# Attention and routing: a row's sends dealt out in three groups between GpSimd's two roots; joined table and first row's norm made in the last turn of the first expert stage

**Trace summary.** One profiled execution on the slowest core, in us unless ns is written; L12 is line 12 of the kernel. 1 busy time (PEld: TensorE's weight loads), 2 busy tenths in 40 slices (PEclk: granted clock), 3 DMA queues, 4 the chain that ended last, 5 costly groups with the idle time before them and its releaser, 6 DMA issues. The chain is left out here.

```text
span 3017.2 us, 54036 instructions
## 1 busy us (share of the span) xinstructions
PE 2788.4 (92%) x16944; PEld 2227.1 (74%) x16944; DVE 2329.6 (77%) x4122; ACT 1803.7 (60%) x3430; POOL 2187.5 (73%) x1437
## 2 busy tenths in 40 slices
PE   6999989989989899899985899999799997999998
PEld 3566656566656566656664899999799997999998
DVE  3999998989988999899997666666467776666665
ACT  4766776667657776677663555555356654555553
POOL 3888998898989889989996665656335557565654
PEclk8999999999999999999998899999899997999999
DMA  6122221122112211221125454545233344454542
GB/s 175 63 106 73 87 73 41 61 88 73 44 59 87 75 42 59 88 75 50 44 80 213 126 124 113 123 114 119 49 102 114 119 129 130 112 125 111 126 110 36
DMA packets 192666, 281.66 MB, mean 93 GB/s; under 512 B 35944, under 2 KB 164623, under 8 KB 184265
## 3 DMA queue, kind: packets, MB, share of 16 engines
q1 hardware_dynamic: 157128, 236.31, 24.0%
q0 software_dynamic: 35328, 42.76, 8.0%
HBM read 197.28 MB, written 94.72 MB: 97 GB/s over the span
## 5 line engine op out<-in xcount | busy, mean ns | idle before, releaser
L550 POOL TENSOR_TENSOR dbu<-du,bb 128x1024 f32<-128x1024 f32 x512 | 1196.3, 2362 | 28.8 <-DVE hs L703 25.5
L703 DVE TENSOR_TENSOR_SCAN hs<-da,dbu 128x1024 f32<-128x1024 f32 x512 | 1150.7, 2279 | 81.4 <-ACT da L638 40.1
L638 ACT ACTIVATE da<-delta 128x512 f32<-128x512 f32 x1024 | 566.4, 594 | 239.1 <-DVE hs L703 228.3
L808 PEld LDWEIGHTS yT<-ident,hs 128*128 128x128 f32 x4096 | 482.0, 146 | 150.7 <-issue 85.9
L808 PE MATMUL yT<-ident,hs 128*128 128x128 f32 x4096 | 541.7, 282 | 18.9 <-DVE hs L703 18.8
L1311 POOL TENSOR_TENSOR ffn_w_lo<-ffn_w,ffn_w_hi 128x512 fp32r<-128x512 f32 x240 | 324.0, 1380 | 93.1 <-ACT ffn_w_hi L1306 93.0
L1391 PE MATMUL ffn_ybank<-ffn_w_hi,ffn_hT_hi 128*128 128x256 f32 x1280 | 366.8, 287 | 0.6 <-DVE ffn_hT_lo L1379 0.6
L1393 PE MATMUL ffn_ybank<-ffn_w_hi,ffn_hT_lo 128*128 128x256 f32 x1280 | 360.8, 282 | 0.0
L1392 PE MATMUL ffn_ybank<-ffn_w_lo,ffn_hT_hi 128*128 128x256 f32 x1280 | 359.7, 281 | 0.0
L1357 PE MATMUL ffn_hbank<-ffn_rowsT_hi,ffn_w_hi 128*128 128x320 f32 x1024 | 339.0, 331 | 3.3 <-POOL ffn_w_lo L1311 3.3
L1368 ACT ACTIVATE ffn_hT_hi<-ffn_hbank,ffn_b 128x320 fp32r<-128x320 f32 x512 | 269.2, 526 | 113.0 <-PE ffn_hbank L1359 112.9
(11 more groups left out here) (254 smaller groups left out, 5016.0 us busy)
## 6 DMA issues: line engine op xcount, KB each, us to landing
bb<-b_rows SPq DMA_DIRECT2D x64, 1024.0 KB, 4.7
ffn_w<-L_ffn_W SPq DMA_DIRECT2D x60, 1024.0 KB, 6.1
slots<-empty SPq DMA_DIRECT2D x40, 530.0 KB, 8.7
empty<-slots SPq DMA_DIRECT2D x16, 662.5 KB, 4.8
ffn_rows<-slots SPq DMA_DIRECT2D x16, 662.5 KB, 4.9
xt<-L_attn_a_x SPq DMA_DIRECT2D x16, 512.0 KB, 4.0
x<-L_attn_a_x SPq DMA_DIRECT2D x16, 512.0 KB, 4.0
x_after_mamba<-x SPq DMA_DIRECT2D x16, 512.0 KB, 2.9
```

Source lines behind the costliest of these rows:

```text
L550: pool.tensor_tensor(dbu[:, s % DEEP], du[:, dt, :].unsqueeze(1).to_broadcast([P, SN, T]), bb[:, q * SN:(q + 1) * SN, :], ALU.mult).then_i ...
L638: ins = act.activation(da[:, s % 2, i, :], delta[:, par, dt, :], ACT.Exp, scale=-float(q * SN + i + 1))
L703: dve.tensor_tensor_scan(flat[0], flat[1], flat[2], 0.0, ALU.mult, ALU.add).then_inc(scanned.sem, 1)
L808: mm = pe.matmul(yT[:, j * P:(j + 1) * P], hs[:, s % DEEP, i, j * P:(j + 1) * P], k.ident[:], start=False, stop=(q == QS - 1 and i == SN - ...
```

**Old kernel.**

| what | us |
|---|---|
| median time of 3 runs | 3017.14 |
| time of the profiled execution | 3018.94 |
| its span | 3017.2 |
| TensorE busy | 2788.4 (92%) |
| VectorE busy | 2329.6 (77%) |
| GpSimd busy | 2187.5 (73%) |
| ScalarE busy | 1803.7 (60%) |
| TensorE busy in 2395 to 2415 us, in attention | 20.00 of 20 |
| TensorE busy in 2155 to 2175 us, granted clock 0.79 | 9.54 of 20 |
| TensorE busy in 2175 to 2195 us, granted clock 0.70 | 15.16 of 20 |

**Computes.**

```python
x = x + mamba(layernorm(x), ...)
x = x + ffn(layernorm(x), Wr, W1, b1, W2, b2)
x = x + attention(layernorm(x), w_q, w_k, w_v)
x = x + ffn(layernorm(x), Wr, W1, b1, W2, b2)
```

```python
q = jnp.einsum('btk,kd->btd', x, w_q)
k = jnp.einsum('btk,kd->btd', x, w_k)
v = jnp.einsum('btk,kd->btd', x, w_v)
scores = jnp.einsum('bqd,bkd->bqk', q, k) * gamma
scores = jnp.where(causal[None, :, :], scores, -jnp.inf)
a = jax.nn.softmax(scores, axis=-1)
y = jnp.einsum('bqt,btd->bqd', a, v)
```

**Patch.** It has two parts. In the attention block's GpSimd program, sends 5 and 6 of a row move from ahead of the root of the routed norm to behind it, where send 7 stands. And the work ahead of attention's first turn moves into the last turn of the first expert stage: turning and joining the weights on TensorE stands between parts 1 and 2 and between parts 2 and 3 of the second product, with its copies on ScalarE and VectorE; the first row's statistics, root and norm stand there too, with the root on GpSimd ahead of the last turn's adds. Tables, norm and the expert stage's result buffer get memory that lasts over both blocks. GpSimd's wait for the last add to land, at the end of the first expert stage, goes; SyncE waits for it in the attention block, ahead of its loads.

```diff
@@ experts, last turn of the first stage: TensorE, ScalarE, VectorE, GpSimd
+                    if nth == 1 and last(turn):
+                        weights_turned(pe)
+                        second_product(pe, turn, par, range(2, 3))
+                        weights_joined(pe)
+                        second_product(pe, turn, par, range(3, NR))
+                    else:
+                        second_product(pe, turn, par, range(2, NR))
...
+                    if nth == 1 and last(turn):
+                        weights_copied(act)
+                        second_part(act, turn, par, range(2, 3))
+                        weights_high(act)
+                        second_part(act, turn, par, range(3, 4))
+                        prompt_apply(act, k.att_norm, k.att_x[:, 0], k.att_xn, 0)
+                        second_part(act, turn, par, range(4, NR))
...
+                    if nth == 1 and last(turn):
+                        first_row_stats(dve)
+                        second_bias(dve, turn, par, range(2, 3))
+                        weights_low(dve)
+                        second_bias(dve, turn, par, range(3, NR))
...
+                    if nth == 1 and last(turn):
+                        prompt_rstd(pool, k.att_norm, 0)
                     add(pool, turn, par)
 
                 turns(pool, one_turn, 1)
-                pool.wait_ge(added.sem, added.at(TURNS - 1, 16 * NR))
+                if nth == 2:
+                    pool.wait_ge(added.sem, added.at(TURNS - 1, 16 * NR))
@@ attend: SyncE
+                sp.wait_ge(k.added1, 16 * NR * 2 * E)
@@ attend: GpSimd
                     if runs(turn - 4) and not is_last(turn - 4):
                         route_send(pool, r, turn - 4, 3, par)
                         route_send(pool, r, turn - 4, 4, par)
-                        route_send(pool, r, turn - 4, 5, par)
-                        route_send(pool, r, turn - 4, 6, par)
                     if runs(turn - 2):
                         prompt_rstd(pool, r.norm, turn - 2)
                     if runs(turn - 4) and not is_last(turn - 4):
+                        route_send(pool, r, turn - 4, 5, par)
+                        route_send(pool, r, turn - 4, 6, par)
                         route_send(pool, r, turn - 4, 7, par)
-                    if runs(turn):
+                    if runs(turn) and not is_first(turn):
                         prompt_rstd(pool, norm, turn)
@@ attend: ScalarE, VectorE, TensorE
-                weights_copied(act)
-
...
-                    if runs(turn):
+                    if runs(turn) and not is_first(turn):
                         take_norm(act, turn, par)
...
-                    if runs(turn):
+                    if runs(turn) and not is_first(turn):
                         take_stats(dve, turn, par)
...
-                weights_turned(pe)
-                weights_joined(pe)
-
```

More of the change, by code:

```diff
@@ L1201, in experts_phase, with sbr, semr @@
     if out is None:
+        k.att = ExitStack()
+        def sbr(n, shape, dt=F32):
+            return k.att.enter_context(nc.sbuf_tensor("a_" + n, shape, dt, side="right"))
+        def semr(n):
+            return k.att.enter_context(nc.semaphore("a_" + n))
+        k.att_y = sbr("y", [P, 2, NR, C])
+        k.att_xn, k.att_norm = sbr("xn", [P, NT, C]), PromptNorm(sbr, semr, k, "norm")
+        k.att_turned = [sbr(n, [P, NC, C]) for n in ("wqT", "wkT")]
+        k.att_tables = [sbr(n, [P, NC, C], F32R) for n in ("wqk_hi", "wqk_lo", "wv_hi", "wv_lo")]
+        k.w_turned, k.w_copied, k.w_joined = semr("w_turned"), semr("w_copied"), semr("w_joined")
+        k.w_hi, k.w_lo = semr("w_hi"), semr("w_lo")
+        k.added1 = semr("added1")
         experts(nc, k, w, name, k.slots1, k.x1.rearrange("b t c -> (b t) c"), 1)
@@ L1235, in experts @@
         hT_hi, hT_lo = (sb(n, [P, NH, ROWS], F32R) for n in ("hT_hi", "hT_lo"))
-        y = sb("y", [P, 2, NR, C])
+        y = k.att_y if nth == 1 else sb("y", [P, 2, NR, C])
         tbank = ctx.enter_context(nc.psum_tensor(name + "_tbank", [P, 2, 512], F32))
@@ L1243, in experts @@
         w_hi, w_lo = Count(sem("w_hi"), 2 * WP), Count(sem("w_lo"), 2 * WP, ahead=2)
-        added, y_free = Count(sem("added"), 16 * NR), Count(sem("y_free"), 1)
+        added, y_free = Count(k.added1 if nth == 1 else sem("added"), 16 * NR), Count(sem("y_free"), 1)
         part_ready, pool_held = Count(sem("part_ready"), 1), sem("pool_held")
@@ L1286, in load_attention, with weights_turned, weights_joined, weights_copied @@
                 sp.dma_start(raw, w[n].rearrange("(k p) n -> p k n", p=P)).then_inc(k.att_ld, 16)
+        q_bank, k_bank, qk_bank = (hbank[:, n, :] for n in range(3))
+        def weights_turned(pe):
+            pe.wait_ge(k.att_ld, 48)
+            for bank, tile in ((q_bank, k.att_raw[0]), (k_bank, k.att_raw[1])):
+                for m in range(NC):
+                    for c in range(NC):
+                        mm = pe.transpose(bank[:, m * C + c * P:m * C + (c + 1) * P], tile[:, c, m * P:(m + 1) * P], k.ident[:])
+                mm.then_inc(k.w_turned, 1)
+        def weights_joined(pe):
+            pe.wait_ge(k.w_copied, 2)
+            wqT, wkT = k.att_turned
+            for c in range(NC):
+                for m in range(NC):
+                    mm = pe.matmul(qk_bank[:, c * C:(c + 1) * C], wqT[:, m, c * P:(c + 1) * P], wkT[:, m, :],
+                                   start=(m == 0), stop=(m == NC - 1))
+            mm.then_inc(k.w_joined, 1)
+        def weights_copied(act):
+            for n, (dst, bank) in enumerate(zip(k.att_turned, (q_bank, k_bank))):
+                act.wait_ge(k.w_turned, n + 1)
+                act.activation(dst[:].rearrange("p m c -> p (m c)"), bank, ACT.Copy).then_inc(k.w_copied, 1)
+        def weights_high(act):
+            wqk_hi, wv_hi = k.att_tables[0], k.att_tables[2]
+            act.wait_ge(k.att_ld, 48)
+            act.activation(wv_hi[:], k.att_raw[2], ACT.Copy).then_inc(k.w_hi, 1)
+            act.wait_ge(k.w_joined, 1)
+            act.activation(wqk_hi[:].rearrange("p k c -> p (k c)"), qk_bank, ACT.Copy).then_inc(k.w_hi, 1)
+        def weights_low(dve):
+            wqk_hi, wqk_lo, wv_hi, wv_lo = k.att_tables
+            dve.wait_ge(k.w_hi, 2)
+            dve.tensor_tensor(wqk_lo[:].rearrange("p k c -> p (k c)"), qk_bank,
+                              wqk_hi[:].rearrange("p k c -> p (k c)").bitcast(F32), ALU.subtract).then_inc(k.w_lo, 1)
+            dve.tensor_tensor(wv_lo[:], k.att_raw[2], wv_hi[:].bitcast(F32), ALU.subtract).then_inc(k.w_lo, 1)
+        def first_row_stats(dve):
+            dve.wait_ge(k.att_x_ld, 32)
+            dve.sem_inc(dve_held, 1)
+            prompt_stats(dve, k.att_norm, k.att_x[:, 0], 0)
         def weight_piece(piece, par, first):
@@ L1483, in one_turn @@
                         turn_rows(pe, turn + 1, pair + par, 1 - par, range(TJ - 1, TJ))
-                    second_product(pe, turn, par, range(2, NR))
+                    if nth == 1 and last(turn):
[5 more added lines that the diff above has]
+                        second_product(pe, turn, par, range(2, NR))
                 turns(pe, one_turn)
@@ L1509, in one_turn @@
                         turned_high(act, turn + 1, range(TJ - 1, TJ))
-                    second_part(act, turn, par, range(2, NR))
+                    if nth == 1 and last(turn):
[5 more added lines that the diff above has]
+                        second_part(act, turn, par, range(4, NR))
+                    else:
+                        second_part(act, turn, par, range(2, NR))
                 turns(act, one_turn)
@@ L1529, in one_turn @@
                         turned_low(dve, turn + 1, range(TJ - 1, TJ))
-                    second_bias(dve, turn, par, range(2, NR))
+                    if nth == 1 and last(turn):
[3 more added lines that the diff above has]
+                        second_bias(dve, turn, par, range(3, NR))
+                    else:
+                        second_bias(dve, turn, par, range(2, NR))
                 turns(dve, one_turn)
@@ L1591, in runs, with is_first @@
     return not isinstance(row, int) or 0 <= row < B
+def is_first(row):
+    return isinstance(row, int) and row == 0
 def is_last(row):
@@ L1607, in attend @@
         BANKS = 8
-        wq, wk, wv = k.att_raw
-        wqT, wkT = (sb(n, [P, NC, C]) for n in ("wqT", "wkT"))
-        wqk_hi, wqk_lo, wv_hi, wv_lo = (sb(n, [P, NC, C], F32R) for n in ("wqk_hi", "wqk_lo", "wv_hi", "wv_lo"))
+        wqk_hi, wqk_lo, wv_hi, wv_lo = k.att_tables
         x2, x3 = k.att_x, sb("x3", [P, 2, NT, C])
-        xn, xnT_hi, xnT_lo = sb("xn", [P, NT, C]), sb("xnT_hi", [P, 2, NC, T], F32R), sb("xnT_lo", [P, 2, NC, T], F32R)
+        xn, xnT_hi, xnT_lo = k.att_xn, sb("xnT_hi", [P, 2, NC, T], F32R), sb("xnT_lo", [P, 2, NC, T], F32R)
         gT_hi, gT_lo = (sb(n, [P, 2, NC, T], F32R) for n in ("gT_hi", "gT_lo"))
@@ L1628, in attend @@
```

(9 more changed lines are left out.)

**Predicted.** It took TensorE as the bound in attention turns that send routed rows, its idle time near nothing. 3017.1 - 4 (handover) + 29.5 (14 turns of 2.11 us) = 3042.6 us; predicted 3042, range 3022 to 3052.

**Outcome.** New time over old: 1.0090, so slower.

| | us, median of its runs | ratio to before, with 95% interval |
|---|---|---|
| before | 3017.72 | |
| after | 3045.18 | 1.0090 [1.0079, 1.0101] |

The change makes the kernel 0.9% slower. First the page of the kernel after: its span, the busy time of its engines, and TensorE with its granted clock in 40 slices.

The account below looks back on a forecast made before the run.

Parts of the forecast that it names:

- the slack in a turn: Attention turn: attention norm ends 2330.00, TensorE turns its result 2330.43; 0.43 us off the 2.54 us later send.
- the gain of the handover: From first expert stage to attention: earlier joined table and norm, dropped wait, less added work and colder clock; about 4 us net.
- Nothing comes earlier: Attention turn: the routed norm's root waits 0.89 us for VectorE, not sends, so drawing two sends from ahead makes nothing earlier.
- the later first send of the next row: Attention turn: matters less, since VectorE hands out that row's addresses behind the stalls; no size given.
- the 9.06 us of weight turns, joining and norm ahead of the first row's turn: Handover: TensorE's stretch from 2173.59 to 2182.65 us goes away when joined table and norm are made early; 9.06 us gained.
- The same turns and joining products: TensorE's last expert turn: turns (1.94 us) and joining products (3.78 us) now stand there, moving its end by up to 5.7 us.
- GpSimd's dropped wait for the landing of its last add: Handover: GpSimd no longer waits for the last scatter, median 3.8 us to landing against 1.56 of instruction; about 2.2 us off.
- The colder clock at the first row: Start of attention: some of the first row meets a colder clock, an estimated 1.5 us lost, from its 0.70 granted there.
- The way to the other side: Attention turns: ScalarE's wait has unseen slack, for instance TensorE's queue runs ahead; handover's full 9 us counts, 3008 us; faster 0.10.

Follow-up runs that it names:

- the handover alone: The changed kernel with sends 5 and 6 put back ahead of the routed norm's root: 3008.70 us, ratio 0.9974 to the kernel before.

**Why the prediction was right, and which of its terms were off.**

It forecast 3042 us, slower, and 3045.18 was measured. The mechanism held. Two sizes were off, the slack in a turn and the gain of the handover, and their errors cancel in part.

**The main cause.** ScalarE's norm of a routed row overwrites a buffer that the sends of the row two before still read, and waits until the last of them has landed. The change put two more sends (0.97 us and 0.30 us of gap each) between the routed norm's root and that last send. ScalarE's wait grew from 0.7 to 3.1 us a turn, and the turn from 19.24 to 21.81 us, with TensorE busy for 18.31 of 20 us in attention where it had been 20.00. From the root to that norm it is 4.06 us with one send between root and landing, 5.35 with two and 6.63 with three. With the two sends put back and the rest of the change kept, the kernel took 3008.7 us (0.9974 of before); with the two sends moved and nothing else changed it took 3054.05 (1.0126). With the sends left where the change puts them and four buffers in place of two, so that the wait hangs on older sends, the turn was 19.31 us and the kernel took 3017.9; the same with the sends back took 3014.8. That shows the wait as the cause: the same move costs 35.0 us with it and 2.1 us, within the noise, without it.

**"Nothing comes earlier" held.** It was said that the root waits for VectorE and not for sends (0.89 us of idle time), so that freeing GpSimd ahead of it gains nothing. After the change the root was released by VectorE as before, with 6.04 us of idle time ahead of it.

**The slack was mis-sized: 0.43 us forecast, none found.** It was read as the gap between the end of ScalarE's attention norm and TensorE's turn of its result, and taken off: 2.54 - 0.43 = 2.11 us a turn, 29.5 us in all. Measured, the whole of the two sends arrived, 2.57 us in the turn read closely, and 34.6 us over the traces (33.05 between the first and the last routed root, 1.56 behind). The distance from the start of ScalarE's routed norm to TensorE's next router scores is 12.01 us before and after, and from the scores to the next root it is 3.19 us before and after (2317.88 to 2321.07, 2322.85 to 2326.04). In the kernel after TensorE idles, so there the chain from norm to scores to root to norm sets the turn; as two of its three distances did not shrink from before, this chain had no room before the change either, though TensorE was then busy all the time. Both limits stood at the same length, and whatever is added to the chain is added to the turn. With four buffers the norm is free of the wait, and the distance from it to the scores grows to 12.63 us with no longer turn. So the gap at one instruction was no slack of the chain; which instruction in those 12.01 us leaves none is not shown. With one send less behind the root (two, where the change has three) the turn was 20.59 us, which fits the same 1.27 us for each send with nothing taken off. It also leaves no term for the later first send of the next row, which the prediction held to matter less.

**The handover was mis-sized: 4 us forecast, 6.7 found in the traces** (36.54 to 29.88 us from the scaling of part 0 of the last expert turn to the first copy of row 0's joined products), and 8 us by the time of the handover alone (0.9974, 5 to 11 us by its interval). Its terms: the 9.06 us of weight turns, joining and norm ahead of the first row's turn did go. The same turns and joining products, put into the last expert turn, were priced at up to 5.7 us by their durations in the idle stretch, where TensorE was granted half its clock (0.50 in 2173.5 to 2175.6 us, the level of 1.2 GHz). In the expert turn they found the full clock (1.00 in 2156 to 2158 us, 2.4 GHz): the turns took 1.04 us in place of 1.94 and the joining products 1.89 in place of 3.78, and the turn's last bias add came only 2.58 us later. GpSimd's dropped wait for the landing of its last add was priced at 2.2 us and gave at most 0.86: from the end of that add's instruction to TensorE's first work in attention it was 7.01 us and is 6.15, so most of this stretch is not that wait. The colder clock at the first row was priced at 1.5 us and took 0.69: from the first row's turn to that copy it was 5.63 us and is 6.32. Sum: 9.06 - 2.58 + 0.86 - 0.69 = 6.65 us.

**The way to the other side fell.** It held that TensorE's queue would make up the stalls, which would leave 3008 us. The handover alone did take 3008.7 us, though this price counted only the 9.06 us and none of the terms against them. But the stalls were not made up: from the third turn between routed roots to the last but one, each took 21.6 us or more, where it had been 19.1 to 19.5.

The forecast is so close in part by luck: the handover came out 2.7 us better and the sends 5 us worse. With the measured parts the sum is 3017.7 - 6.7 + 34.6 = 3045.6 us.

On the profile's way of showing a send: the Trainium skill, page "Perfetto Trace Analysis", section "DMA Instruction — SWDGE (GPSIMD)", says that the interval of such an instruction ends when its descriptors are made, and not when the data has moved. The trace agrees: ScalarE was released 1.16 us after the end of the last send's instruction, in both kernels. The Trainium skill, page "DMA: Bandwidth & Descriptors", section "Anatomy of one DMA — SWDGE (gpsimd) path", gives a fixed cost of about 2.0 us for each such transfer. The trace agrees: over the whole kernel before, the sends landed in 2.1 us at the least and 2.8 at the median.

**What to carry to other kernels.**

A transfer that reads a buffer holds it until it has landed, so its place in the issuing engine's order is a deadline for whoever writes the buffer next. Before sends are moved behind other work, look for that writer: if it already waits for a landing, however briefly (here 0.7 us a turn), each send moved ahead of the last one can cost its whole length in every turn, as here. A gap at one instruction (here 0.43 us) is not the slack of the chain: cut the whole cycle into distances (here 12.01, 3.19 and 4.06 us) and see in a second kernel which of them shrink when something is added to one of them. Here none did. And price work that moves to a busy stretch at that stretch's clock.

**What the runs showed of the hardware that was not expected.**

- TensorE was 92% busy over the span both before and after, while its turn in attention grew from 19.24 to 21.81 us. The loss shows in the stretch itself (20.00 of 20 us busy before, 18.31 after), in the waits, and in the period of a repeated instruction.
- The same transposes took 1.94 us where TensorE had stood idle for 10.46 us (granted clock 0.50 in 2173.5 to 2175.6 us) and 1.04 us in the middle of products (granted clock 1.00 in 2156 to 2158 us); the joining products took 3.78 and 1.89 us.
- A loop body of four turns in place of two, run twice, has one turn of 25.0 to 25.1 us at its jump back, against 19.3 for the others. VectorE's idle time there ends with nothing that the profile shows (5.70 us). That it is the loading of instructions was not shown.
- With four buffers the next expert stage began with a wait of 10.4 us with the sends dealt out and 7.9 us with them back, where the kernel before has 5.3. What it hangs on was left open.
